# Attention sums over pairs of rounds added on GpSimd, a third buffer of exponentials, and four expert slots

## The chip, the cores and the metric

The kernel runs on one core of one Trainium2 chip. The metric is the device time of that core in microseconds (us); the kernel before is given as a median of 3 runs. The profile is one further execution with the hardware profiler on. Engines: TensorE (PE), its weight loads (PEld), VectorE (DVE), ScalarE (ACT), GpSimd (POOL), and SyncE (SP), which issues DMAs.

## The reference, cut to what matters

Two layers with a layer norm after each part: causal attention, a ternary FFN, a selective scan (Mamba), and a mixture of 64 experts. Two parts matter here.

```python
# attention: x (4, 1024, 512), 16 heads of 32
scores = einsum('bhqd,bhkd->bhqk', rope(q), rope(k)) / sqrt(32)
scores = where(causal, scores, min)
probs  = softmax(scores)                 # exp(.) / sum of exp(.)
attn   = einsum('bhqk,bhkd->bhqd', probs, v)
# experts: 64 experts, 64 rows each, D = 512, F = 192
h = silu(xg @ w1.T) * (xg @ v1.T);  y = h @ w2;  out.at[token].add(weight * y)
```

The kernel never forms `probs`. It keeps exponentials of shifted scores, multiplies them with the values into `o_acc` and with a matrix of ones into `l_acc` (the denominators, already spread over the 32 rows of a head), and multiplies `o_acc` by the reciprocal of `l_acc`.

## The kernel before, in words

The program is seven phases, one after the other with a barrier between: attention, FFN, front and scan of the Mamba layer, route, experts, final norm. The order of work on each engine is written out by hand and held together by semaphores that count.

**Attention.** For each of 4 batches there are 4 groups of 4 heads (`g`), and for each group two blocks of 512 queries (`qb`). The schedule repeats, for each group: projection A0 of group g+2, block qb 0, projection A1, block qb 1. Block 0 has 4 rounds (tiles of 128 keys), block 1 has 8: 12 rounds for each group, 16 groups, 32 blocks. On the diagonal a round's queries shrink: the widths are 512, 384, 256, 128 in block 0 and 512 (four times), 512, 384, 256, 128 in block 1. In round s (function `attend`, L431 onwards) TensorE computes the scores of round s+1, one head after the other (`scores`, L450), into three PSUM banks. ScalarE turns each into exponentials (L365), which go to one of two buffers, `probs[:, r % 2]`. Then TensorE multiplies the exponentials of round s with the values, and then with ones (`values`, L460, called twice); the second product raises `pv_done`, and only then may ScalarE write the exponentials of round s+2. Four heads stand side by side in the array, 32 columns each, and a product of 4 heads shows as 8 matmuls.

Between these lie the *pieces* (L420): plain scores for the next group, of which VectorE takes the row maxima (L540). `PIECES_IN` gives 0, 0, 0, 4 pieces to the rounds of block 0 and 5, 8, 8, 8, 8, 7, 0, 0 to those of block 1. `some(quarter)` issues a quarter of a round's pieces. After a block VectorE takes the reciprocal of `l_acc` into `rec` (L562) and multiplies (L564).

GpSimd rotates q and k of group g+2 during block 1 (`rotate`, L285: for each of q and k two products and a sum of 128x1024, then the low parts of both, L297) and then issues 8 DMAs that stack them (L199). ScalarE makes the high parts (`split`, L338) after the exponentials of step `HIGH_STEP` = 2. The last group of the last batch has no pieces and no rotation beside it, as nothing follows.

**Route and experts.** Expert weights come in pairs of experts, 2.36 MB each, in two DMAs (`load_slot`, L1642). There are `TURN` = 8 slots. The first two pairs (`EARLY` = 2) are loaded by SP during the route phase (L1751), the next six when the expert phase begins, and each later pair into its slot when the pair before in that slot is done (`down_done`, L2091 to L2093). For each of 32 pairs: GpSimd gathers rows (L2132), three pairs ahead; TensorE transposes them, multiplies with w1 and v1 (`widen`), with w2 (`narrow`, after the `widen` of the next pair but for the last of a turn); VectorE weighs; GpSimd adds the result into memory with a scatter (L2143), each of which waits for the one before. The route phase also clears half of the output accumulator from a tile of zeros of 576 columns, which GpSimd sets at its start (L1765, L1788).

Of the kernel before, what the change touches and what calls it, by code (L numbers as in the profile page):

```python
# [4 lines left out]
F32 = mybir.dt.float32  # L5
# [64 lines left out]
def attention_body(nc, x, xT, wqT, wkT, wvT, woT, cos, sin, x1, w1T, w2T, shared):  # L70
# [21 lines left out]
    HIGH_STEP = 2  # L92
# [49 lines left out]

    def score_of(b, ci, step, h):

        return (b * TURN_ROUNDS + round_of(ci, step)) * HG + h

    with ExitStack() as ctx:
# [17 lines left out]
        probs = sb("probs", [P, 2, HG, BANK])  # L165
        rec = sb("rec", [P, BANK])
# [17 lines left out]
        sc_full, exp_done, pv_done = sem("sc_full"), sem("exp_done"), sem("pv_done")  # L184
        rec_done, block_done = sem("rec_done"), sem("block_done")
# [78 lines left out]
        def _(pool):  # L264
# [20 lines left out]
            def rotate(b, j):  # L285
                for qk in range(2):
# [6 lines left out]
                    pool.tensor_tensor(raw[:, qk, :], raw[:, qk, :], swap[:, qk, :], ALU.add).then_inc(rotated, 1)  # L293
                for qk in range(2):
# [4 lines left out]

            def turn(b, last):  # L300
                for stage, i, u in schedule(last)[0]:
                    if stage == "A1":
                        rotate(b, i)

                        pool.wait_ge(pv_done, b * TURN_ROUNDS + (i - 1) * ROUNDS + 2)
                        pool.sem_inc(stackable, 1)
                        stack_part(pool, i, PARTS - 1, stacked_p)

            for j in range(2):
                rotate(0, j)  # L310
                pool.sem_inc(stackable, 1)
# [5 lines left out]
        def _(act):  # L317
# [32 lines left out]
            def turn(b, last):  # L350
                for stage, i, u in schedule(last)[0]:
# [4 lines left out]
                    if stage == "C":  # L356
                        g, more = i // QB, not (last and i // QB == GROUPS - 1)
                        for s, (qb, kt) in enumerate(STEPS[i % QB]):
                            r = b * TURN_ROUNDS + round_of(i, s)
                            q0 = max(0, kt * P - qb * BANK)  # L360

                            act.wait_ge(pv_done, r + 1)
                            for h in range(HG):
                                act.wait_ge(sc_full, score_of(b, i, s, h) + 1)
                                act.activation(probs[:, round_of(i, s) % 2, h, q0:], sc_T[score_of(b, i, s, h) % SC][:, q0:], ACT.Exp, scale=SCALE)\  # L365
# [24 lines left out]
        def _(pe):  # L390
# [41 lines left out]
            def attend(b, i, u, more):  # L432
# [23 lines left out]
                def values(s, acc, rows):  # L456
                    qb, kt = steps[s]
                    q0 = max(0, kt * P - qb * BANK)
                    for h in range(HG):
                        last = pe.matmul(acc[h * DH:(h + 1) * DH, q0:], rows(kt, h), probs[:, round_of(i, s) % 2, h, q0:],  # L460
                                         start=s == 0, stop=s == len(steps) - 1)
                    return last

                scores(0, range(HG))
                for s in range(len(steps)):
# [6 lines left out]
                    for q, heads in enumerate(((0, 1), (2,), (3,))):  # L472
# [1934 lines left out]
```

## Time and profile before

| | us |
|---|---|
| median of 3 runs | 4650.61 (4650.16 to 4652.99) |
| profiled execution, device time | 4660.54 |
| span of its trace | 4659.0 |
| attention, its steady part and output projections | about 100 to 1360 |
| route phase | about 3930 to 4225 |
| expert phase | about 4225 to 4578 |

Over the span PE is busy 85%, DVE 61%, ACT 49%, POOL 44%; mean granted clock 0.933 of full speed. Busy shares are means over phases with different limits, so a change in one phase has to be read from that phase alone.

### The profile page before, as it was taken

Reading aid. Unit: us, or ns where it says so; the run is one execution under the profiler, and the core shown is the slowest. Engines: PE = TensorE matmul, PEld = TensorE weight load, DVE = VectorE, ACT = ScalarE, POOL = GpSimd, SP = SyncE. Lnnn points to the kernel's source line nnn. Section 1 sums busy time; section 2 is a strip of 40 time slices with the busy share of each in tenths; the row PEclk is TensorE's granted clock in tenths of the full one; section 3 lists DMA queues with packets and bytes.
Section 4 is the critical chain, followed back from the end, with each engine's and each line's share of the span. In section 5 each row is a group of like instructions: output and inputs, shape, how many; then the busy total and the mean of one; then the engine's idle time right before and its main releaser. Section 6 shows DMA issues by size and latency. Waiting matters only on the chain. (4 is left out here: it accounts for less than half of the span.)

```text
span 4659.0 us, 59856 instructions
## 1 busy us (share of the span) xinstructions
PE 3979.2 (85%) x21463; PEld 2578.7 (55%) x21463; DVE 2853.4 (61%) x4125; ACT 2262.9 (49%) x4047; POOL 2060.0 (44%) x1028
## 2 busy tenths in 40 slices
PE   8999999999869999799999199999999996993661
PEld 4444444444427777665655077777777775781220
DVE  2553553553542222346877799999999997583115
ACT  1332332333332222325454399999999997331110
POOL 4331331321101122102222499999999996431230
PEclk8999999999979999999999599999999998996786
DMA  3122211221131101122222322322231212667986
GB/s 118 46 55 64 73 39 53 73 69 42 38 128 55 36 18 36 56 73 95 97 92 91 128 75 73 109 71 75 73 109 64 82 37 74 220 211 234 289 244 232
DMA packets 186696, 448.10 MB, mean 96 GB/s; under 512 B 18161, under 2 KB 19825, under 8 KB 185937
## 3 DMA queue, kind: packets, MB, share of 16 engines
q1 hardware_dynamic: 162432, 376.33, 24.6%
q0 software_dynamic: 19792, 60.19, 4.7%
q10 hardware_dynamic: 4224, 8.39, 0.5%
q8 instruction: 143, 2.34, 0.2%
q14 instruction: 105, 0.85, 0.1%
HBM read 266.31 MB, written 127.94 MB: 85 GB/s over the span
## 5 line engine op out<-in xcount | busy, mean ns | idle before, releaser
L1453 POOL TENSOR_TENSOR sc_hb<-sc_w,sc_b_all 128x2048 f32<-128x2048 f32 x256 | 1157.1, 4553 | 33.0 <-PE sc_turn L1525 17.0
L1487 ACT ACTIVATE sc_decay<-sc_dt,sc_a_neg 128x512 f32<-128x512 f32 x1024 | 824.2, 805 | 36.7 <-DVE sc_hb L1592 32.4
L1477 ACT ACTIVATE sc_h_T<-sc_turn,sc_c_col 128x512 f32<-128x512 f32 x1024 | 814.2, 795 | 2.8 <-PE sc_turn L1525 2.4
L1525 PE MATMUL sc_turn<-sc_ident,sc_hb 128*128 128x128 f32 x4096 | 659.7, 284 | 117.8 <-ACT sc_h_T L1477 54.8
L1525 PEld LDWEIGHTS sc_turn<-sc_ident,sc_hb 128*128 128x128 f32 x4096 | 441.8, 141 | 345.9 <-ACT sc_h_T L1477 220.7
L1592 DVE TENSOR_TENSOR_SCAN sc_hb<-sc_decay,sc_hb 128x512 f32<-128x512 f32 x512 | 602.5, 1214 | 12.1 <-POOL sc_hb L1453 5.0
L1592 DVE TENSOR_TENSOR_SCAN sc_hb<-sc_decay,sc_state,sc_hb 128x512 f32<-128x512 f32 x512 | 609.0, 1261 | 0.4 <-issue 0.3
L1531 PE MATMUL sc_y_acc<-sc_ident,sc_h_T 128*128 128x128 f32 x4096 | 598.6, 273 | 0.0
L365 ACT ACTIVATE at_probs<-at_sc_T 128x512 f32<-128x512 f32 (+3 forms) x768 | 329.3, 501 | 343.9 <-PE at_sc_T L453 285.6
L1531 PEld LDWEIGHTS sc_y_acc<-sc_ident,sc_h_T 128*128 128x128 f32 x4096 | 478.4, 141 | 0.1
L540 DVE TENSOR_REDUCE at_part_max<-at_misc 128x1 f32<-128x512 f32 (+3 forms) x512 | 277.0, 584 | 120.7 <-PE at_misc L423 71.4
L540 DVE TENSOR_REDUCE at_max_col<-at_misc 128x1 f32<-128x128 f32 (+3 forms) x256 | 119.9, 487 | 360.0 <-PE at_misc L423 357.6
L450 PE MATMUL at_sc_T<-at_q_st,at_k_st 97*128 97x512 f32 (+3 forms) x768 | 293.6, 428 | 39.6 <-ACT at_probs L365 27.3
L695 POOL TENSOR_TENSOR ff_hl<-ff_hid,ff_hh 128x512 fp32r<-128x512 f32 x88 | 113.5, 1290 | 466.6 <-ACT ff_hh L728 466.6
L289 POOL TENSOR_TENSOR shared<-shared,at_cos 128x1024 f32<-128x1024 f32 x32 | 75.9, 2371 | 549.0 <-DVE at_high L534 549.0
L851 DVE TENSOR_TENSOR ff_hid<-ff_up,ff_gate 128x512 f32<-128x512 f32 x88 | 60.8, 691 | 391.0 <-ACT ff_gate L723 391.0
L420 PE MATMUL at_misc<-at_k_st,at_q_st 96*128 96x512 f32 (+3 forms) x768 | 289.4, 430 | 1.8 <-DVE at_max_col L540 1.3
L1046 POOL TENSOR_SCALAR fr_series<-shared 128x512 f32<-128x512 f32 x56 | 55.1, 984 | 510.0 <-ACT shared L1112 318.0
L420 PEld LDWEIGHTS at_misc<-at_k_st,at_q_st 96*128 96x128 f32 x768 | 150.9, 200 | 174.9 <-issue 157.0
L400 PE MATMUL at_misc<-shared 128*128 128x512 f32 x512 | 231.0, 605 | 14.8 <-DMA shared<-in_xT 14.8
L1179 PE MATMUL fr_ring<-fr_xh,fr_wh 128*128 128x512 f32 x512 | 218.3, 426 | 22.2 <-ACTq L1133 16.3
L450 PEld LDWEIGHTS at_sc_T<-at_q_st,at_k_st 97*128 97x128 f32 x768 | 152.0, 200 | 122.4 <-ACT at_probs L365 67.2
(256 smaller groups left out, 6973.8 us busy)
## 6 DMA issues: line engine op xcount, KB each, us to landing
ex_w<-in_w SPq DMA_DIRECT2D x32, 1536.0 KB, 13.0
sc_b_all<-bc_d SPq DMA_DIRECT2D x32, 1024.0 KB, 12.3
ex_w<-in_w SPq DMA_DIRECT2D x32, 768.0 KB, 19.4
at_q_st<-at_high SPq DMA_DIRECT2D x128, 128.0 KB, 3.4
sz_d<-fr_sz SPq DMA_DIRECT2D x64, 256.0 KB, 2.0
xs_d<-fr_xs SPq DMA_DIRECT2D x64, 256.0 KB, 2.0
dt_d<-shared SPq DMA_DIRECT2D x64, 256.0 KB, 2.1
sc_dt<-dt_d SPq DMA_DIRECT2D x16, 1024.0 KB, 5.1
```

Source lines behind the costliest of these rows:

```text
L365: act.activation(probs[:, round_of(i, s) % 2, h, q0:], sc_T[score_of(b, i, s, h) % SC][:, q0:], ACT.Exp, scale=SCALE)\
L400: last = pe.matmul(misc[bank_of(b, u + qk)][:], (w_q, w_k)[qk][:, k, (j % GROUPS) * P:(j % GROUPS + 1) * P], x_T[:, k, half * BANK:(half + ...
L420: last = pe.matmul(bank[:, 0:nk], q_st[0:STACK, j % 2, h, qt * P:(qt + 1) * P], k_st[0:STACK, j % 2, h, k0:k0 + nk], start=True, stop=not ...
L450: last = pe.matmul(sc_T[score_of(b, i, s, h) % SC][:, q0:], k_st[:, g % 2, h, kt * P:(kt + 1) * P], q_st[:, g % 2, h, qb * BANK + q0:(qb + ...
L540: dve.tensor_reduce(dst, misc[bank_of(b, v)][:, 0:nk], AX, ALU.max).then_inc(misc_free[bank_of(b, v)], 1)
L1179: last = pe.matmul(ring[u % RING][:], w[:, k, col:col + P], part[:, k], start=k == 0 and w is wh and part is xh, stop=k == KD - 1 and w is wl)
L1453: pool.tensor_tensor(hb[:, n % STATE_SLOTS], w[:, i % 2], b_all[:, i // 2, n].unsqueeze(1).broadcast_to([P, GROUP, CHUNK]), ALU.mult)\
L1477: act.activation(h_T[:, (n * BLOCKS + k) % TURN_SLOTS], turn_b[k % 2][:], ACT.Copy, scale=c_col[:, i // 2, k, n:n + 1]).then_inc(h_T_done, 1)
L1487: act.activation(decay[c % 2][:], dt[:, i % 2, c], ACT.Exp, scale=a_neg[:, i % 2 * GROUP + c, n:n + 1]).then_inc(decay_done, 1)
L1525: last = pe.transpose(turn_b[k % 2][:, c], hb[:, n % STATE_SLOTS, c, k * P:(k + 1) * P], ident[:])
L1531: last = pe.matmul(y_acc[c][:, k * P:(k + 1) * P], h_T[:, (n * BLOCKS + k) % TURN_SLOTS, c], ident[:], start=False, stop=n == N_ST - 1 and ...
L1592: dve.tensor_tensor_scan(hb[:, n % STATE_SLOTS, c], decay[c % 2][:], hb[:, n % STATE_SLOTS, c], state[:, i % 2 * GROUP + c, n:n + 1] if i ...
```

## The change

Attention: one buffer more for the exponentials (`PROBS` = 3), and the products with ones for each two rounds instead of each one. GpSimd adds the exponentials of an odd step onto those of the even step before (`add_pair`), in place; TensorE multiplies that sum with ones (`sums`) two steps later, just ahead of `values`, and for the last pair at the end of the block. The rotation is split up between these additions, and `HIGH_STEP` is 4. The reciprocal goes straight into `out_T`. Experts: four slots, and none is loaded in the route phase. Route: the tile of zeros has 4096 columns, so that its DMA is contiguous. Cut to its core:

```diff
-    HIGH_STEP = 2
+    HIGH_STEP = 4
+    PROBS = 3
...
-        probs = sb("probs", [P, 2, HG, BANK])
-        rec = sb("rec", [P, BANK])
+        probs = sb("probs", [P, PROBS, HG, BANK])
...
+            def add_pair(b, i, s):
+                qb, kt = STEPS[i % QB][s + 1]
+                q0 = max(0, kt * P - qb * BANK)
+                r = round_no(b, i, s)
+                first, second = (probs[:, x % PROBS, :, q0:] for x in (r, r + 1))
+                pool.wait_ge(pv_done, r + 1 + 2)
+                pool.wait_ge(exp_done, (r + 2) * HG + HG)
+                pool.tensor_tensor(first, first, second, ALU.add).then_inc(pair_added, 1)
...
                     if stage == "A1":
-                        rotate(b, i)
-                        pool.wait_ge(pv_done, b * TURN_ROUNDS + (i - 1) * ROUNDS + 2)
-                        pool.sem_inc(stackable, 1)
-                        stack_part(pool, i, PARTS - 1, stacked_p)
+                        rotate(b, i, (0,))
+                    if stage == "C":
+                        j = i // QB + 2
+                        rotates = i % QB and not (last and j >= GROUPS)
+                        for s in range(0, len(STEPS[i % QB]), 2):
+                            add_pair(b, i, s)
+                            if rotates and s == 0:
+                                rotate(b, j, (1,))
+                            if rotates and s == 2:
+                                lower(b, j)
+                        if rotates:
+                            pool.wait_ge(pv_done, b * TURN_ROUNDS + (j - 1) * ROUNDS + 2)
+                            pool.sem_inc(stackable, 1)
+                            stack_part(pool, j, PARTS - 1, stacked_p)
...
-                            act.wait_ge(pv_done, r + 1)
+                            if r % 2 and r >= PROBS:
+                                act.wait_ge(ones_done, (r - PROBS) // 2 + 1)
+                            elif r >= PROBS:
+                                act.wait_ge(pair_added, (r - PROBS) // 2 + 1)
+                                act.wait_ge(pv_done, r - PROBS + 1 + 2)
...
+                def sums(s):
+                    qb, kt = steps[s]
+                    q0 = max(0, kt * P - qb * BANK)
+                    pe.wait_ge(pair_added, pair_no(b, i, s) + 1)
+                    for h in range(HG):
+                        last = pe.matmul(l_acc[h * DH:(h + 1) * DH, q0:], ones[:], probs[:, round_no(b, i, s) % PROBS, h, q0:],
+                                         start=s == 0, stop=s == len(steps) - 2)
+                    last.then_inc(ones_done, 1)
...
-                    for q, heads in enumerate(((0, 1), (2,), (3,))):
+                    for q, heads in enumerate(((0, 1), (2,))):
                         if s + 1 < len(steps):
                             scores(s + 1, heads)
-                        if q < 2:
-                            some(q)
+                        some(q)
+                    with_sums = s >= 2 and s % 2 == 0
+                    if with_sums:
+                        sums(s - 2)
+                    elif s + 1 < len(steps):
+                        scores(s + 1, (3,))
...
-                    values(s, o_acc, lambda kt, h: v_all[:, kt, (g * HG + h) * DH:(g * HG + h + 1) * DH])
+                    values(s)
+                    if with_sums:
+                        scores(s + 1, (3,))
                     some(2)
-                    values(s, l_acc, lambda kt, h: ones[:]).then_inc(pv_done, 1)
                     some(3)
+                    if s == len(steps) - 1:
+                        sums(s - 1)
...
-EARLY = 2
...
-                if b < EARLY:
-                    load_slot(sp, slots[b], w13, w2, b, slot_loaded)
...
-TURN = 8
+TURN = 4
...
+            for s in range(TURN):
+                load(0, s, True)
             with sp.Fori(1, PAIRS // TURN) as q:
                 for s in range(TURN):
-                    sp.wait_ge(down_done, q * TURN + s + 1)
-                    load_slot(sp, slots[s], w13, w2, q * TURN + s, w_loaded[s])
+                    load(q, s)
```

## Rows read from the trace of the kernel before

**Rows 1.** Busy time by stretch: length, PE, PEld, DVE, ACT, POOL busy, clock, DMA.

```profile
100.00:1360.00 1260.00, 1191.39 (x6464) 554.32 (x6464) 603.36 (x1014) 423.14 (x931) 318.08 (x224) 0.97 0.21 59
4226.00:4257.00 31.00, 1.48 (x5) 0.90 (x5) 12.31 (x32) 1.71 (x2) 4.99 (x10) 0.50 1.00 317
4269.00:4520.00 251.00, 167.56 (x723) 67.71 (x722) 34.05 (x98) 36.80 (x78) 71.19 (x95) 0.82 1.00 286
4520.00:4568.00 48.00, 35.82 (x190) 14.60 (x190) 8.68 (x25) 7.54 (x19) 19.38 (x25) 0.94 0.44 75
```

**Rows 2.** Timeline of PE in one block 1: start, us, operation, idle before.

```profile
197.57 1.06 PE L460 MATMUL at_o_acc<-at_probs,at_v_all 128*32 128x512 f32 x8
...
209.17 0.50 PE L450 MATMUL at_sc_T<-at_q_st,at_k_st 97*128 97x512 f32 x1 [1.06 <-ACT at_probs L365]
...
221.11 1.06 PE L460 MATMUL at_o_acc<-at_probs,at_v_all 128*32 128x512 f32 x8
...
230.38 0.64 PE L460 MATMUL at_o_acc<-at_probs,at_v_all 128*32 128x256 f32 x8
230.83 0.61 PE L460 MATMUL at_l_acc<-at_probs,at_ones 128*32 128x256 f32 x8
231.38 0.28 PE L429 MATMUL at_misc<-at_ident,at_max_col 128*32 128x128 f32 x1
...
232.17 4.13 PE L400 MATMUL at_misc<-shared 128*128 128x512 f32 x9
```

**Rows 3.** Timeline of PE in the block 0 that follows.

```profile
242.77 1.07 PE L460 MATMUL at_o_acc<-at_probs,at_v_all 128*32 128x512 f32 x8
243.65 1.04 PE L460 MATMUL at_l_acc<-at_probs,at_ones 128*32 128x512 f32 x8
244.62 0.39 PE L450 MATMUL at_sc_T<-at_q_st,at_k_st 97*128 97x256 f32 x1
...
251.74 7.09 PE L400 MATMUL at_misc<-shared 128*128 128x512 f32 x16
```

**Rows 4.** Timeline of ACT in the last group, exponentials.

```profile
1292.59 0.61 ACT L365 ACTIVATE at_probs<-at_sc_T 128x128 f32<-128x128 f32 x3 [1.44 <-PE at_sc_T L453]
...
1306.48 2.06 ACT L365 ACTIVATE at_probs<-at_sc_T 128x512 f32<-128x512 f32 x4 [1.47 <-PE at_sc_T L450]
```

**Rows 5.** Timeline of POOL beside the same block 1.

```profile
200.30 2.38 POOL L289 TENSOR_TENSOR shared<-shared,at_cos 128x1024 f32<-128x1024 f32 x1
...
207.50 4.68 POOL L297 TENSOR_TENSOR at_low<-shared,at_high 128x1024 fp32r<-128x1024 f32 x2
```

**Rows 6.** Page, costliest groups: a POOL addition in the scan phase.

```profile
L1453 POOL TENSOR_TENSOR sc_hb<-sc_w,sc_b_all 128x2048 f32<-128x2048 f32 x256 | 1157.1, 4553 | 33.0 <-PE sc_turn L1525 17.0
```

**Rows 7.** Groups of DVE instructions, 193.4 to 251.8 us: count, busy, mean ns.

```profile
L540 DVE TENSOR_REDUCE at_part_max<-at_misc 128x1 f32<-128x512 f32 (+3 forms) x32 | 17.3, 585 | 8.1 <-PE at_misc L423 4.8 <-PE at_misc L420 3.2
L540 DVE TENSOR_REDUCE at_max_col<-at_misc 128x1 f32<-128x128 f32 (+3 forms) x15 | 6.8, 473 | 17.8 <-PE at_misc L423 17.7
```

**Rows 8.** Timeline of SP, expert phase: weight loads of pairs 8 and 31.

```profile
4269.58 0.39 SPq L1644 DMA_DIRECT2D ex_w<-in_w  x1
...
4500.02 0.38 SPq L1644 DMA_DIRECT2D ex_w<-in_w  x1
```

**Rows 9.** Timeline of POOL: the last scatter.

```profile
4566.85 1.55 POOL L2143 DMA_INDIRECT acc_d<-ex_y,ex_put  x1 [4.08 <-DMA acc_d<-ex_y,ex_put]
```

**Rows 10.** The tiles of the expert weights: their DMAs.

```profile
DMA to landing us min/median/max: 7.7/17.8/35.8
```

**Rows 11.** Timeline of PE, start of the last group.

```profile
1280.61 0.79 PE L450 MATMUL at_sc_T<-at_q_st,at_k_st 97*128 97x512 f32 x1 [3.64 <-DMA at_q_st<-at_max_row]
```

**Rows 12.** Busy time by stretch, right after that wait.

```profile
1281.00:1289.00 8.00, 8.00 (x32) 3.26 (x31) 0.12 (x1) 4.35 (x8) 0.00 (x0) 0.50 0.94 382
```

**Rows 13.** Groups of POOL instructions in the route phase.

```profile
L1765 POOL MEMSET rt_zeros<- 128x576 f32 x1 | 0.6, 592 | 0.0
```

**Rows 14.** Timeline of ACT at the start of the route phase.

```profile
3944.95 0.63 ACT L1818 ACTIVATE rt_yh<-rt_yg 128x512 fp32r<-128x512 f32 x1 [10.48 <-DMA rt_yg<-yg_d]
```

More of the change, by code:

```diff
@@ L283, in _, with rotate @@
                 pool.sem_inc(stored[i], 16)
-            def rotate(b, j):
-                for qk in range(2):
+            def rotate(b, j, both=range(2)):
+                for qk in both:
                     n = (b * GROUPS + j) * 2 + qk
@@ L1747, in _ @@
             sp.dma_start(key_c[:], keys).then_inc(loaded, 16)
-            for b in range(B):
-                turn(b, first=b == 0, last=b == B - 1)
-                if b < EARLY:
-                    load_slot(sp, slots[b], w13, w2, b, slot_loaded)
+            turn(0, first=True)
+            with sp.Fori(1, B - 1) as b:
+                turn(b)
+            turn(B - 1, last=True)
             store_keys(B - 1, 0)
@@ L1786, in split @@
                 if h == HALVES - 1:
-                    pool.dma_start(second[b], zeros[:, 0:D].unsqueeze(1).broadcast_to([P, ZERO_ROWS, D])).then_inc(zeroed, 16)
+                    pool.dma_start(second[b], zeros[:]).then_inc(zeroed, 16)
             with pool.Fori(0, B - 1) as b:
@@ L2032 @@
 AHEAD = 3
-TURN = 8
+TURN = 4
 def expert_phase(nc, key_d, xw_d, w13, w2, acc_d):
-    with ExitStack() as outer:
-        slots = [expert_slot(nc, outer, s) for s in range(EARLY)]
-        route_body(*HELD.pop(), w13, w2, slots)
-        expert_body(nc, key_d, xw_d, w13, w2, acc_d, slots)
-def expert_body(nc, key_d, xw_d, w13, w2, acc_d, slots):
     with ExitStack() as ctx:
@@ L2058, in expert_body @@
         take, put = sb("take", [P, TURN], U32), sb("put", [P, TURN], U32)
-        slots = slots + [expert_slot(nc, ctx, s) for s in range(len(slots), TURN)]
+        w13_sb, w2_sb = sb("w13", [P, TURN, 2, KD, 2 * FF]), sb("w2", [FP, TURN, 2, FK, D])
         xg = sb("xg", [P, TURN, ROW])
@@ L2187, in widen @@
                         for i in range(2):
-                            last = pe.matmul(up[b][halves[i]], x_T[:, b, k, halves[i]], slots[s][0][:, i, k],
+                            last = pe.matmul(up[b][halves[i]], x_T[:, b, k, halves[i]], w13_sb[:, s, i, k],
                                              start=k == 0, stop=k == KD - 1)
@@ L2207, in narrow @@
                         for i in range(2):
-                            last = pe.matmul(down[b][halves[i]], h_T[:, b, k, halves[i]], slots[s][1][:, i, k],
+                            last = pe.matmul(down[b][halves[i]], h_T[:, b, k, halves[i]], w2_sb[:, s, i, k],
                                              start=k == 0, stop=k == FK - 1)
```

58 lines of the change are left out of this document (29 added, 29 removed).

## The prediction, made before the change was run

> **What bounds the kernel now.** I read three views, in this order. First the busy time by stretch, for each of the two phases touched. In attention TensorE is busy 1191 of 1260 us, POOL only 318, ScalarE 423 [rows 1]: TensorE sets the time, and work taken from it shortens the phase if nothing new makes it wait. In the expert phase TensorE is busy two thirds of the time, and the DMA engines are full, 1.00, from 4226 to 4520 us; then come 48 us at a share of 0.44, in which pairs already loaded are worked off [rows 1]. There the transfers set the pace, then the chain of pairs that is left. Second, the timelines, for what a product with ones costs where it stands and for what it would have to wait for [rows 2 to 5]. Third, the loads and the scatters of the expert phase [rows 8 to 10].
>
> **What leaves TensorE.** A product with ones of 512 columns holds the engine from 243.65 to 244.62, 0.97 us [rows 3]; one of 256 from 230.83 to 231.38, 0.55 [rows 2]. I take 0.76 for 384 and 0.34 for 128, from the line through these two. Block 1 has five of 512 and one of each other width: 4.85 + 0.76 + 0.55 + 0.34 = 6.5 us. Block 0 has one of each: 2.6 us. What comes back are products over pairs, as wide as the pair's first step. They stand directly beside a product with the values, where one of 512 takes 243.65 - 242.77 = 0.88 [rows 3] and one of 256 takes 230.83 - 230.38 = 0.45 [rows 2]. Block 1: 3 x 0.88 + 0.45 = 3.1; block 0: 0.88 + 0.45 = 1.3. The net is 3.4 and 1.3 us, 4.7 for each group. Moving the split of ScalarE from step 2 to step 4 takes away a wait of 1.06 us of TensorE for an exponential that stood behind it [rows 2]: 5.7 us, the ceiling, 92 us over 16 groups.
>
> **What GpSimd gets.** The trace has no such addition in attention. The nearest rows are the 128x2048 addition of the scan, 4.55 us [rows 6], and the 128x1024 products of the rotation, 2.38 [rows 5]: 2.2 to 2.3 ns a column. Four heads of 512, 384 and 128 columns are 2048, 1536 and 512: 4.55, 3.45 and 1.2 us. In block 1 its queue is rotation of q until 200.3, addition 1, rotation of k (7.2), addition 2, low parts (4.7), addition 3, addition 4. It would be free at 200.3 + 4.55 = 204.9, 212.1, 216.6, 221.3 and 224.8 us on the clock of the trace.
>
> When does TensorE ask? The third sum stands ahead of step 6, which began at 230.38 [rows 2]. By then five products of 512 and one of 384 are gone (5.6), the wait is gone (1.06), one score has moved behind (0.2), and two sums are added (1.8): it asks at about 225.1, and addition 3 ended at 224.8. The second sum stands ahead of step 4, which began at 221.11: minus 3.9, 1.06 and 0.4, plus 0.88 is 216.6, and addition 2 ends at 216.6. So both just fit, with no slack. The same walk for the exponentials: those of steps 3, 5 and 7 now start only when a sum is through, 2.06 us for four of 512 and 0.2 to 0.25 each for 128 [rows 4], and TensorE has pieces and scores to do meanwhile. At the end of the block there is no cover: from the third sum's end, the exponentials of step 7 (1.1), addition 4 (1.2 and some 0.2 of signals), the last sum. TensorE waits there 1.2 us more than now. Block 1 gives 3.4 + 1.06 - 1.2 = 3.2 us: it would end at 229.0 instead of 232.17.
>
> In block 0 rounds are short, there are no pieces until step 3, and the first addition has no cover: the values of step 0 leave the buffer at 243.7 [rows 3] and the addition (3.45, and 0.15 of signals) runs to 247.3. TensorE has four scores, the values of step 1 and three scores to do, 2.7 us, and asks at 246.4. That is 0.9 us, and the last addition costs 0.1. Block 0 gives 1.3 - 1.0 = 0.3 us.
>
> VectorE is the next in line: 47 maxima take 24.1 us, 0.51 each [rows 7], 4.1 us for 8 pieces, while the shortest round of TensorE falls to about 4.2 and pieces come in bursts of four against three banks. Bounds: 0 where the banks hold, 1.5 us for a group (0.3 in each of five rounds) where they don't. I take 0.5, nearer to the first, as the mean just fits. The sum for each group is 3.2 + 0.3 - 0.5 = 3.0 us, 45 us for the 15 groups with pieces. The last group has no pieces: two rounds of block 1 there last 7.0 us now, and the new ring of addition 4.55, sum 0.88, exponentials 2.06 and signals 0.4 takes 7.9. I count 1 us lost. Attention: 44 us gained. Bounds of this part: 0 (additions a quarter slower, below) and 92 (the ceiling).
>
> **The expert phase.** Pair by pair it goes at (4500.02 - 4269.58)/23 = 10.0 us [rows 8], with the DMA full. After the change four pairs (9.4 MB at 317 GB/s [rows 1], 30 us) are in at 4256; then the queue is empty until the first slot comes free, at 4269.6 [rows 8]. Pair 4, alone, lands after some 8 us (the shortest landing is 7.7 [rows 10]), at 4278, and 27 more at 10.0 give 4548 for the last, 28 us later than now (4520). But now some five pairs wait, loaded, when the loads end, and are worked off until the last scatter at 4566.85 [rows 9]; with four slots only one or two are left. If weights set the pace, the last pair needs some 12 us more: 4560, 7 us earlier than now. If the scatters, each behind the one before, keep their 10 us while the DMA is full, three to four are left at 4548 and go at some 5.7 each: 4571, 4 us later. I take 6 us lost, a little above both, as short queues must now and then run dry. The bound upwards is a rival below.
>
> **Priced at nothing.** The zeros cost 592 ns for 576 columns [rows 13], so an estimate of 4.2 for 4096; ScalarE needs the identity made after them, but goes on to a wait of 10.48 us for the first load of this phase [rows 14], which covers it. Without that cover it would be 3.6 us. The two early loads leave a phase that TensorE bounds, so nothing is gained there. The reciprocal writes elsewhere, same work.
>
> **The sum.** -44 + 6 = -38 us. The profiled execution would go from 4660.5 to 4622.5, its span from 4659.0 to 4621. The runs shown lie 9.9 us under it, so the median goes from 4650.6 to 4612.6; I say 4613.
>
> **Rivals.** (1) *The ceiling*: waits on GpSimd find cover everywhere. 92 - 6: 4565 us. For it: no engine but TensorE is over half busy in attention. Against: the two additions without slack and those without cover. (2) *GpSimd becomes the bound*: its additions here walk over strided rows of a tile of three buffers, and no row shows that. A quarter more on each adds 1.1, 1.1 and 0.9 before the third sum, 3 us for each group, and the 45 us are gone: 4656. (3) *Slower, four slots starve the experts*: one slot's round is its load, up to 35.8 us to landing [rows 10], and 12 us from weights to `down_done`; 48/4 = 12 us for a pair instead of 10.0, 62 us over 31 pairs. 4650.6 - 44 + 62 = 4669. It decides from 11.4 us for a pair. For it: loads take 17.8 us in the median even with eight slots. Against: that is what a full DMA shows with about two pairs in flight, and four slots keep two in flight. (4) *Slower, the clock*: TensorE's granted clock was 0.50, the lower of its two levels, for 8 us right after an idle time of 3.64 us, and a matmul then took 0.79 instead of 0.50 [rows 11, 12]. If the new waits of block 0 let it fall in each of 15 groups, 8 us at half clock cost 4 each: 60 us, 4673. Against: the waits worked out are 1.2 us at most, and in the whole of attention, with waits of 1.06 in it, the clock was 0.97 [rows 1].
>
> The Trainium skill speaks against the change: "GPSIMD Engine Reference", section "Engine selection", advises VectorE for an elementwise addition, as GpSimd takes about twice as long. Its price for GpSimd, 4497 ns for 2048 columns, agrees with the 4553 of the scan [rows 6]. By its 2293 ns for VectorE an estimate for the six additions of a group (8192 columns) is 9.2 us there; VectorE's maxima would wait behind them, and the sum would lose by that what the shorter additions save.
>
> **Chances.** Forecast 0.66 (4590 to 4635), ceiling 0.08, GpSimd bound 0.10, starved experts 0.11, clock 0.05. What a measurement can tell from no change is 0.2%, 9.3 us. Rival 2 is no change, the forecast and rival 1 faster, 3 and 4 slower: 0.74, 0.10, 0.16. The range goes from 4575, between forecast and ceiling, to 4660, which takes in rival 2 and the milder half of starvation.
>
> **What would show it.** In the profile after: products with ones x512 of 512 columns and x256 of 256 instead of x1536 in all; additions of POOL in attention at 4.5 us; TensorE's wait for POOL in attention, in total, near 16 x 2.2 = 35 us; exponentials no longer behind a split; the ending of attention 44 us earlier. In the expert phase: pairs still 10 us apart, a DMA gap near 4256 to 4270 shifted by the gain, the tail after the last load shorter than 48 us. It is wrong if POOL additions take over 5 us, if pairs are over 11 us apart, or if PEclk in attention falls below the 0.97 of now.

## The result, and the profile after

The changed kernel takes 4607.24 us (median of 4 runs, 4598.82 to 4613.27) against 4651.80 for the kernel before (4 runs, 4650.16 to 4656.14): a ratio of 0.9891, with a 95% interval of 0.9874 to 0.9908. It is 1.1% faster, 44.6 us; the forecast was 4613. Its profiled execution is its slowest, 4613.27 us with a span of 4611.7, against 4660.54 and 4659.0 before.

Three stretches of the two traces say where the time went. From the first product with the values to the last product with ones, attention went from 1208.6 to 1164.5 us: 44.1 less. From the load of the keys to the first load of the final norm, the expert phase went from 353.0 to 354.8. The other phases together gave 5 of the span's 47. So the gain is nearly all attention's.

First the page: the new group, and what waits in front of it. Columns: count, busy us, mean ns, idle before and its main releaser.

```profile
L318 POOL TENSOR_TENSOR at_probs<-at_probs 128x1536 f32<-128x1536 f32 (+1 forms) x96 | 297.4, 3098 | 472.1 <-PE at_o_acc L497 361.4
```

Its groups by shape, 100 to 1300 us, show what an addition over four strided rows costs:

```profile
L318 POOL TENSOR_TENSOR at_probs<-at_probs 128x2048 f32<-128x2048 f32 x32 | 146.5, 4579 | 22.8 <-PE at_o_acc L497 13.0 <-ACT at_probs L401 9.8
L318 POOL TENSOR_TENSOR at_probs<-at_probs 128x1536 f32<-128x1536 f32 x32 | 110.3, 3448 | 358.0 <-PE at_o_acc L497 348.3 <-ACT at_probs L401 8.6
...
L318 POOL TENSOR_TENSOR at_probs<-at_probs 128x512 f32<-128x512 f32 x32 | 40.5, 1266 | 91.2 <-ACT at_probs L401 91.2
```

That is 4.58, 3.45 and 1.27 us, the prices taken from [rows 6] (4.55, 3.45, 1.2): the strides cost nothing. Next the timeline of POOL beside the block 1 of [rows 5], which answers the walk of GpSimd's queue (start, duration, operation, idle before it):

```profile
196.25 4.58 POOL L318 TENSOR_TENSOR at_probs<-at_probs 128x2048 f32<-128x2048 f32 x1
...
207.99 4.58 POOL L318 TENSOR_TENSOR at_probs<-at_probs 128x2048 f32<-128x2048 f32 x1
212.53 4.69 POOL L307 TENSOR_TENSOR at_low<-shared,at_high 128x1024 fp32r<-128x1024 f32 x2
217.30 3.47 POOL L318 TENSOR_TENSOR at_probs<-at_probs 128x1536 f32<-128x1536 f32 x1
223.64 1.26 POOL L318 TENSOR_TENSOR at_probs<-at_probs 128x512 f32<-128x512 f32 x1 [2.87 <-ACT at_probs L401]
```

And TensorE in that block and in the block 0 behind it, the lines that answer [rows 2] and [rows 3]:

```profile
193.76 1.07 PE L497 MATMUL at_o_acc<-at_probs,at_v_all 128*32 128x512 f32 x8
194.76 0.62 PE L456 MATMUL at_misc<-at_k_st,at_q_st 96*128 96x512 f32 x2
...
212.76 1.06 PE L507 MATMUL at_l_acc<-at_probs,at_ones 128*32 128x512 f32 x8
213.64 1.04 PE L497 MATMUL at_o_acc<-at_probs,at_v_all 128*32 128x512 f32 x8
...
221.32 1.06 PE L507 MATMUL at_l_acc<-at_probs,at_ones 128*32 128x512 f32 x8
...
223.55 0.42 PE L497 MATMUL at_o_acc<-at_probs,at_v_all 128*32 128x128 f32 x8 [0.26 <-ACT at_probs L401]
224.96 0.64 PE L507 MATMUL at_l_acc<-at_probs,at_ones 128*32 128x256 f32 x8 [0.98 <-POOL at_probs L318]
225.53 7.13 PE L436 MATMUL at_misc<-shared 128*128 128x512 f32 x16
...
240.81 1.07 PE L507 MATMUL at_l_acc<-at_probs,at_ones 128*32 128x512 f32 x8 [0.72 <-POOL at_probs L318]
...
244.45 0.64 PE L507 MATMUL at_l_acc<-at_probs,at_ones 128*32 128x256 f32 x8 [0.19 <-POOL at_probs L318]
```

Addition 2 ends at 212.57 and the sum that needs it starts at 212.76 with no idle time shown; addition 3 ends at 220.77 and its sum starts at 221.32. The waits that are shown stand where no work covers them: 0.98 us at the end of block 1, 0.72 and 0.19 in block 0. From the first product with the values to the next projection block 1 takes 225.53 - 193.76 = 31.77 us; before it was 232.17 - 197.57 = 34.60 [rows 2].

One group (block 1 and block 0, with their projections) repeats with a period, read here as the distance of VectorE's reciprocals: 64.81 us before, 61.97 after. Busy time in one such period, before and then after (length, PE, PEld, DVE, ACT, POOL, clock, DMA):

```profile
171.00:235.81 64.81, 62.98 (x387) 30.06 (x386) 35.04 (x58) 24.80 (x55) 22.70 (x17) 1.00 0.30 82
```

```profile
171.00:232.97 61.97, 58.82 (x338) 28.87 (x337) 34.40 (x57) 24.66 (x56) 41.20 (x22) 1.00 0.30 85
```

TensorE sheds 62.98 - 58.82 = 4.16 us of busy time, but its idle time grows from 1.83 to 3.15. The period is 2.84 shorter. The list of waits of the attention phase names where the idle time stands. First after, then before (total us, times, longest):

```profile
PE at_l_acc L507 <- POOL at_probs L318: 31.7, 47, 1.6
...
PE at_sc_T L486 <- ACT at_probs L401: 13.7, 30, 1.6
```

```profile
PE at_sc_T L450 <- ACT at_probs L365: 27.3, 35, 1.6
```

A wait for POOL of 31.7 us is new, and the wait behind the split has halved. In the expert phase, the stretches that answer [rows 1], and the 10 us in which the DMA queue has run dry:

```profile
4210.00:4220.00 10.00, 8.82 (x44) 3.55 (x40) 0.92 (x4) 1.53 (x4) 0.00 (x0) 0.84 0.23 50
```

```profile
4221.00:4472.00 251.00, 168.05 (x754) 68.60 (x751) 34.61 (x103) 46.79 (x89) 75.13 (x100) 0.84 0.96 293
4472.00:4500.00 28.00, 21.15 (x90) 8.56 (x90) 4.03 (x12) 5.73 (x12) 9.01 (x12) 0.81 0.98 285
4500.00:4521.00 21.00, 12.14 (x64) 4.54 (x64) 3.17 (x7) 2.46 (x7) 5.80 (x7) 0.91 0.32 47
```

### The profile page after: what moved, and what is told of

Same layout as the page of the kernel before. It is cut to its first block and busy times, and to the rows that moved or that the text cites. A ratio compares the mean times of both kernels' runs of the same rounds, so it can differ in the third digit from the quotient of the medians.

```text
span 4611.7 us, 58698 instructions
## 1 busy us (share of the span) xinstructions
PE 3909.9 (85%) x20695; PEld 2557.9 (55%) x20695; DVE 2843.7 (62%) x4125; ACT 2272.3 (49%) x4055; POOL 2357.2 (51%) x1124
## 5 line engine op out<-in xcount | busy, mean ns | idle before, releaser
L318 POOL TENSOR_TENSOR at_probs<-at_probs 128x1536 f32<-128x1536 f32 (+1 forms) x96 | 297.4, 3098 | 472.1 <-PE at_o_acc L497 361.4
L486 PE MATMUL at_sc_T<-at_q_st,at_k_st 97*128 97x512 f32 (+3 forms) x768 | 298.1, 434 | 19.7 <-ACT at_probs L401 13.7
L1232 PE MATMUL fr_ring<-fr_xl,fr_wh 128*128 128x512 f32 x512 | 207.7, 406 | 0.0
```

The lines of the kernel that those rows point to most:

```text
L318: pool.tensor_tensor(first, first, second, ALU.add).then_inc(pair_added, 1)
L486: last = pe.matmul(sc_T[score_of(b, i, s, h) % SC][:, q0:], k_st[:, g % 2, h, kt * P:(kt + 1) * P], q_st[:, g % 2, h, qb * BANK + q0:(qb + ...
L1232: last = pe.matmul(ring[u % RING][:], w[:, k, col:col + P], part[:, k], start=k == 0 and w is wh and part is xh, stop=k == KD - 1 and w is wl)
```

## The experiments

Each was compared with the kernel before on the same chip; ratios are to that. "Attention" and "experts" are the two stretches above, in the profiled execution (before: 1208.6 and 353.0; after: 1164.5 and 354.8). "Base" says which kernel the edit was made to.

### Which half of the change

**attn_only.** Base: after, with the route and expert phases of before (eight slots, two early loads, small zeros).

> The attention part of the change alone; route and expert phases as in the kernel before (eight slots, two pairs loaded early). Theory: the whole gain is in attention, 44 us, and the expert part costs 2 us, so this runs 44 us under the kernel before (about 4607) and its attention ends 45 us earlier. Rival (the expert part helps, since the tail after the last load is shorter): this is slower than the changed kernel by 5 us or more, about 4612 or above. Rival (the expert part costs what the bytes say, 2 pairs and a gap, some 27 us): this reaches 4580.

4603.35 us, 0.988 [0.9842, 0.9918]; attention 1160.0, experts 348.4.

**experts_only.** Base: before, with the route and expert phases of after.

> The route and expert part of the change alone, on the attention of before: four slots, no early load, contiguous zeros. Theory: 0 to 6 us slower than before (4651 to 4657), pairs 9.7 to 10 us apart, last scatter 343 us after the first load. Rival (four slots starve): pairs over 11 us apart and 30 us or more slower. Rival (it helps): 5 us or more faster.

4643.96 us, 0.9977 [0.996, 0.9994]; attention 1206.7, experts 339.3. Attention alone carries the whole gain, its interval covering that of the full change. Four slots alone cost nothing; if anything they give.

**slots8.** Base: after.

```diff
-TURN = 4
+TURN = 8
```

> The changed kernel with eight slots instead of four, still without the early loads. Theory (the DMA engines and the chain of scatters set the pace, not the slots): no gap in the DMA after the first four pairs, a longer tail of loaded pairs, last scatter within 5 us of the changed kernel's, time within 0.2% of it (4598 to 4616). Rival (the gap of 12 us costs its length): 12 us faster than the changed kernel.

4637.45 us, 0.9961 [0.994, 0.9983]; in its profiled execution (4620.46 us) attention 1167.6, experts 355.6. There is no dry stretch at the start of the phase, the DMA share is 0.99 for 310 us, then 48 us at 0.41, as before [rows 1]; loads queue longer:

```profile
DMA to landing us min/median/max: 7.2/29.2/36.8
```

So both shapes of the phase are real, a gap with a short tail or no gap with a long one, and in these two traces they end alike. The timed runs say otherwise, and the expectation of 4598 to 4616 missed: the median is 34 us above that of attn_only on the same chip, with intervals that do not touch. The trace is of the second fastest of ten runs, and no stretch of it shows where the time went; the mean granted clock was 0.927 to 0.930 in all ten, against 0.931 to 0.934 in attn_only. Eight slots without the early loads are thus slower for a reason that stays open.

**after_again.** The changed kernel once more, as a neighbour for the last three experiments.

> The changed kernel, unaltered, for comparison on the same chip. Attention from the first product with values to the last with ones 1164 to 1168 us; 1.0 to 1.1% under the kernel before; its expert phase between 338 and 355 us, as it was in the four executions traced so far with the same expert code.

4610.69 us, 0.9917 [0.9892, 0.9942]; attention 1167.6, experts 343.1.

**direct_last_8early.** Base: direct_last (below), with the expert part of before.

> As direct_last, with the route and expert phases of the kernel before (eight slots, two pairs loaded early). On one chip with direct_last it settles what four slots cost or bring. Theory: no more than the scatter of the expert phase from one execution to the next, some 5 us either way in the medians. Rival (four slots bring something, as experts_only ran 0.2% under the kernel before): this is slower than direct_last by 8 us or more. Rival (they cost): faster by 8 us or more.

4589.56 us, 0.9869 [0.9845, 0.9894], beside 4590.33 for direct_last with four slots: 0.8 us between the two, on one chip. Experts 343.2 and 338.8. Over all traces of this study the phase took 338.7 to 362.5 us with four slots (9 traces of the same code) and 343.2 to 353.0 with eight slots and two early loads (4 traces). The expert part of the change, as a whole, is worth nothing that can be told; its parts (slots, early loads, zeros) were not run one by one, but for the slots in slots8.

### Which half of the attention gain

**high4.** Base: before.

```diff
-    HIGH_STEP = 2
+    HIGH_STEP = 4
```

> The kernel before with HIGH_STEP 4 instead of 2 and nothing else. Theory: the wait of 1.06 us of TensorE for an exponential behind the split goes in each of the 14 groups that rotate, 15 us faster (0.3%). Rival (the low parts and stacks come later and the wait only moves): within 0.1%.

4632.80 us, 0.9951 [0.9929, 0.9973]; attention 1184.8. One number brings 21 us in the timed runs. The period of a group falls from 64.81 to 63.50, and busy time says how much of that is idle time:

```profile
171.00:234.50 63.50, 62.74 (x386) 29.99 (x385) 35.07 (x57) 24.93 (x55) 22.79 (x16) 1.00 0.29 84
```

```profile
PE at_sc_T L450 <- ACT at_probs L365: 12.4, 21, 1.6
```

Its columns are those of the two rows above, and the second line is the wait. Idle is 0.76 here against 1.83 before, 1.07 less; the wait of 27.3 us has gone to 12.4, which over the 14 groups that rotate is 1.06 each. The other 0.24 of the 1.31 us is busy time (62.98 to 62.74), of which no line shows the cause. 1.31 us is about 18 over 14 groups; the rest of the 23.8 lies in one block of before that took 46.14 instead of 44.57, and around the output projections.

**after_high2.** Base: after.

```diff
-    HIGH_STEP = 4
+    HIGH_STEP = 2
```

> The changed kernel with HIGH_STEP 2 as before. The kernel before gained 24 us in attention from HIGH_STEP 4 alone. Theory (that gain and the one of the pairs add up): attention 15 to 30 us longer than in the changed kernel, as ScalarE now stands at step 2 waiting for the rotation of k, which here comes after an addition and so 4 us later still. Rival (the gain of HIGH_STEP is contained in that of the pairs): within 5 us.

4746.42 us, 1.0193 [1.0166, 1.022]; attention 1292.9. This was taken for a repeat of high4 with the sign turned, and it is another thing: 9.7 us for each regular block 1 (52.19 against 42.47). The timeline of ACT:

```profile
217.92 1.06 ACT L372 ACTIVATE at_high<-shared 128x1024 fp32r<-128x1024 f32 x1 [8.31 <-POOL shared L302]
218.88 2.06 ACT L401 ACTIVATE at_probs<-at_sc_T 128x512 f32<-128x512 f32 x4
```

GpSimd now rotates k behind addition 1. A split at step 2 comes ahead of it, ScalarE stands for 8.31 us, and the exponentials of the next step stand behind it. Of the 128 us of attention 52 are longer busy time of TensorE, at a lower clock (the last section). In the changed kernel the step of the split and the place of the rotation belong together; the one is cheap only with the other.

### What the additions cost

**tiny_add.** Base: after. The additions cover 8 columns of each head, so the sums of the odd steps are left out; the waits and their order stay.

```diff
-                pool.tensor_tensor(first, first, second, ALU.add).then_inc(pair_added, 1)
+                pool.tensor_tensor(first[:, :, 0:8], first[:, :, 0:8], second[:, :, 0:8], ALU.add).then_inc(pair_added, 1)
```

> The changed kernel with each addition on GpSimd cut to 8 columns of each head, so the denominators are not the reference's; all waits and the products stay. It shows what the length of the additions costs. Theory: TensorE waits for POOL 32 us in the changed kernel (in block 0 and at the ends of blocks), of which the ends keep the time of the exponentials; 25 to 35 us faster than the changed kernel. Rival (the waits are hidden by what TensorE would wait for anyway, the exponentials of odd steps or the maxima of VectorE): less than 10 us.

4581.16 us, 0.9843 [0.9806, 0.988]; attention 1137.6, 27 below the changed kernel, and no wait of PE for POOL is left in the list. The period is about 60.5 us (41.3 and 18.7 to 20.1):

```profile
171.00:231.50 60.50, 58.76 (x338) 28.86 (x337) 34.30 (x57) 24.55 (x56) 24.20 (x22) 1.00 0.30 86
```

PE is as busy as after (58.76 against 58.82), so the 1.5 us of difference are idle time (3.15 to 1.74), and they are what the length of the additions costs a group. Another 0.98 of idle time, against the 0.76 of high4, is still there with additions of almost no length. It also bounds what any faster adder could bring in this order of work: some 27 us.

**pool_later.** Base: after. A spare product ahead of each of the 96 additions, behind its waits; forecast at 0.95 us, it took 1.03, 99.3 us in all.

```diff
                 pool.wait_ge(exp_done, (r + 2) * HG + HG)
+                pool.tensor_tensor(spare[:], cos_t[:, 0:400], sin_t[:, 0:400], ALU.mult)
                 pool.tensor_tensor(first, first, second, ALU.add).then_inc(pair_added, 1)
```

> The changed kernel with a spare product of 128x400 on GpSimd (some 0.95 us, by the 2.3 ns a column of the rotation) ahead of each of the 96 additions. Theory (additions 2 and 3 of block 1 end just as TensorE asks, addition 1 of block 0 later than it asks, the last ones have slack for none): TensorE waits longer by 2.8 us in block 1 (three additions in a row on one busy queue) plus 0.95 in block 0; the spare product ahead of the last additions runs while they wait and costs nothing. 45 to 55 us slower than the changed kernel. Rival (there is slack in block 1 after all): only block 0 pays, 15 us.

4707.51 us, 1.0127 [1.0081, 1.0173]; attention 1255.8, 91 above the changed kernel, where 45 to 55 had been expected. The expectation let the last additions absorb theirs: the spare work had been thought of as ahead of the waits, and it stands behind them. In the list of waits PE's own wait for POOL grew from 31.7 to 108.2 us, by 76.5 of the 99.3; the rest of the 91 is time at a lower clock, as TensorE's busy time in attention grew by 18 us with the same products (the last section). So most of each delay came back as a wait, and no addition has much slack. The line:

```profile
PE at_l_acc L509 <- POOL at_probs L320: 108.2, 68, 2.6
```

**direct_last.** Base: after. The last two steps of each block are not added; TensorE multiplies each with ones itself, right behind its product with the values.

```diff
+    def direct(r):
+        return r % ROUNDS in (2, 3, 10, 11)
...
                         for s in range(0, len(STEPS[i % QB]), 2):
-                            add_pair(b, i, s)
+                            if s < len(STEPS[i % QB]) - 2:
+                                add_pair(b, i, s)
...
                     values(s)
+                    if s >= len(steps) - 2:
+                        sums(s)
...
-                    if s == len(steps) - 1:
-                        sums(s - 1)
```

> The changed kernel, but the last pair of each block (widths 256 and 128) isn't added on GpSimd: TensorE multiplies both with ones at once, right behind their products with the values. It adds 0.3 us of products and takes away the end of block that waits for exponentials, addition and sum one after the other (1.41 us from 223.55 to 224.96 in the changed kernel). Theory: each of 32 blocks ends 1.0 to 1.3 us earlier: 32 to 40 us faster than the changed kernel. Rival (the next block's start is set by the reciprocal or the row maxima): under 10 us.

4590.33 us, 0.987 [0.9843, 0.9898], the fastest version together with direct_last_8early; 20 us below after_again on the same chip. Attention is 1152.2, so 12 to 15 of it is there and not the 32 to 40 expected; the rest of the 20 is the expert phase (338.8 against 343.1). The end of block 1, and then block 0:

```profile
221.55 0.61 PE L522 MATMUL at_l_acc<-at_probs,at_ones 128*32 128x256 f32 x8
...
223.11 0.40 PE L522 MATMUL at_l_acc<-at_probs,at_ones 128*32 128x128 f32 x8
223.44 7.13 PE L449 MATMUL at_misc<-shared 128*128 128x512 f32 x16
...
238.72 1.06 PE L522 MATMUL at_l_acc<-at_probs,at_ones 128*32 128x512 f32 x8 [0.72 <-POOL at_probs L327]
...
241.43 0.33 PE L469 MATMUL at_misc<-at_k_st,at_q_st 96*128 96x128 f32 x1 [0.45 <-DMA at_k_st<-at_low]
```

Block 1 is 1.7 us shorter (40.8 against 42.47): its uncovered last addition is gone. Block 0 is 0.5 longer (about 20.0 against 19.5). Its end had waited only 0.19 us for POOL, since pieces cover it; the 0.72 at its first sum stays; and now a piece comes early enough to wait 0.45 us for the DMA that stacks k. The edit pays in block 1 alone; direct sums there only were not run.

### Another engine, another order

**dve_add.** Base: after, with `add_pair` on VectorE, behind the maxima of the odd step.

```diff
-                            add_pair(b, i, s)
...
+                            if s % 2:
+                                add_pair(b, i, s - 1)
```

> The changed kernel with the additions on VectorE instead of GpSimd, each after the maxima of its pair's second step. An estimate from the rule of the Trainium skill for VectorE (2293 ns for 2048 columns): six additions of a group take 9.2 us there. Theory: VectorE is at 85% beside the pieces, so its maxima and the additions delay each other and TensorE waits for banks; block 0 gains some 1.5 us, block 1 loses 2 to 5: 0 to 50 us slower than the changed kernel. Rival (the shorter addition wins): up to 30 us faster.

4846.14 us, 1.0395 [1.0348, 1.0441]; attention 1404.4, 240 above the changed kernel, where 0 to 50 had been expected. An addition stands in VectorE's queue in order, and waits there for TensorE's product with the values and for exponentials (49.7 us), with maxima behind it that free TensorE's three banks:

```profile
PE at_misc L445 <- DVE at_part_max L582: 98.4, 45, 3.8
...
DVE at_probs L591 <- PE at_o_acc L486: 213.2, 17, 33.1
```

TensorE's idle time explains 134 of the 240 us: beside the 98.4 (3.8 in the changed kernel) it waits 55.5 for sums (31.7) and 19.8 for row maxima (1.1). The other 106 are longer busy time, 1191 us against 1085 for the same products, at a mean granted clock of 0.87 in attention instead of 0.97. The expectation had no such term. The additions were also longer than their columns say, and so was GpSimd's work beside them (groups of DVE, then of POOL):

```profile
L591 DVE TENSOR_TENSOR at_probs<-at_probs 128x2048 f32<-128x2048 f32 x31 | 105.7, 3410 | 2.1 <-PE at_o_acc L486 2.1
...
L591 DVE TENSOR_TENSOR at_probs<-at_probs 128x1536 f32<-128x1536 f32 x31 | 54.4, 1754 | 211.1 <-PE at_o_acc L486 211.1
```

```profile
L307 POOL TENSOR_TENSOR at_low<-shared,at_high 128x1024 fp32r<-128x1024 f32 x28 | 94.4, 3393 | 180.2 <-ACT at_high L361 180.2
```

**pieces.** Base: after. The pieces are spread more evenly, two into the rounds that lack cover.

```diff
-    PIECES_IN = [0, 0, 0, 4, 5, 8, 8, 8, 8, 7, 0, 0]
+    PIECES_IN = [0, 0, 4, 4, 4, 7, 7, 7, 7, 6, 2, 0]
```

> The changed kernel with the pieces spread otherwise over the rounds: 0, 0, 4, 4 and 4, 7, 7, 7, 7, 6, 2, 0 instead of 0, 0, 0, 4 and 5, 8, 8, 8, 8, 7, 0, 0. Theory: two pieces stand ahead of the first sum of block 0 and cover its wait of 0.7 us, two stand in step 6 and cover part of the wait at the end, and shorter rounds lessen VectorE's bursts: 10 to 20 us faster. Rival (the second and third sums of block 1 are asked for earlier and wait instead, the queue of GpSimd being full): within 5 us.

4660.72 us, 1.0018 [0.9996, 1.0041]; attention 1221.4, 57 above the changed kernel where 10 to 20 below was expected. Block 1 hardly changed (42.4 to 42.9, once 44.1); block 0 grew by 2.3 to 6.5 us. The waits and the line in block 0:

```profile
PE at_misc L465 <- DVE at_max_col L599: 22.7, 16, 1.4
PE at_misc L456 <- DMA at_k_st<-at_low: 20.9, 11, 3.1
```

```profile
248.87 0.47 PE L456 MATMUL at_misc<-at_k_st,at_q_st 96*128 96x128 f32 x1 [2.35 <-DMA at_k_st<-at_low]
...
250.20 1.94 PE L507 MATMUL at_l_acc<-at_probs,at_ones 128*32 128x512 f32 x8
```

The first line is the group's row maxima, which TensorE transposes in round 10: with two pieces in that round the last of them come later (1.1 us of this wait in the changed kernel). The second belongs to block 0, whose pieces need the stacked q and k of the next group. In the changed kernel SP issues those DMAs in five groups of four, 2.5 to 3.9 us each; the first and the last:

```profile
223.67 2.70 SPq L228 DMA_DIRECT2D at_q_st<-at_max_row  x4
...
236.67 2.51 SPq L208 DMA_DIRECT2D at_k_st<-at_low  x4
```

Their issue ends at 239.2, when round 2 of block 0 begins, and their data land later still. The pieces of round 3, from 242.48, show no wait for them; a piece in round 2 waits. So the three zeros at the block's start are a due time, and what looks like an empty round without cover can't take this work. What the 1.94 us product shows besides (1.06 elsewhere) is told below.

## Why the prediction held, and where it did not

**What bounds it** held. TensorE sets the pace of attention, the page's gain is there, and the expert phase moved by less than its own scatter.

**Prices on GpSimd, and the walk of its queue** held. The additions were forecast to end 204.9, 216.6 and (third) 224.8 on the old clock. Counted from block 1's first product with the values (197.57 before, 193.76 after) that is 7.3, 19.0 and 27.2; measured 7.1, 18.8 and 27.0. "No slack" is what pool_later bears out: most of the delays came back as waits, 76.5 of 99.3 us. One slip stands in the walk: its own terms put the third sum at 225.3 and not 225.1, which on the same count is 27.7 after that first product; the sum started at 27.6 (221.32).

**The split, 1.06 us a group**, was right as idle time (1.07 in high4) and too small as time: 1.31, with 0.24 of busy time. The forecast also counted it in 15 groups, where only 14 rotate; in the third group of the last batch high4 gained nothing (37.55 before, 37.53). 14 x 1.31 = 18 us, and high4's whole 21 us in the timed runs are nearly half of the gain. It owes nothing to the additions.

**What leaves TensorE, 4.7 us a group**, is the term that was mis-sized. Its busy time in a period fell by 4.16 (62.98 to 58.82), 0.24 of it by the split and 3.92 by the pairs; counted by products it is 4.0. A product with the values takes 0.88 when a product with ones stands behind it [rows 3] and 1.00 when it stands alone (193.76 to 194.76 after). The forecast subtracted products with ones, 0.97 each, though in block 0 the two stood side by side, and left the remaining product at its short price. Counted start to start, block 0 went from (1.85 + 1.43 + 1.00 + 0.35 + 0.35) = 4.98 to (1.00 + 0.78 + 0.88 + 0.58 + 0.36 + 0.57) = 4.17: 0.8 and not 1.3. Block 1, counted in the same way, went from 13.1 to 9.9: 3.2 and not 3.4.

**The uncovered waits, 1.2 + 1.0 us**, were a little too large for those that were named: 0.98 at the end of block 1, 0.72 + 0.19 in block 0, and 31.7 us over the phase where 35 was forecast. tiny_add prices the length of the additions at 1.5 us a group; the other 0.98 that the pairs add to the idle time was not traced to one wait. As the products of block 0 were taken too high and the waits nearly right, block 0's gain of 0.3 was in fact 0.08 (8.89 us from its first product with the values to the next projection, 8.97 before).

**VectorE's banks, 0.5 us a group**: its wait, an idle time of 3.8 us before the pieces over the whole phase, is 0.25 a group. Also too large.

Together the pairs brought 63.50 - 61.97 = 1.53 us a group: 3.92 less work and 2.39 more idle time (0.76 to 3.15). 4.7 - 2.7 = 2.0 was forecast, and the split brought 0.25 more than forecast: 2.84 against 3.0. The group came out right because terms that were off pulled in opposite directions, which is luck in part. The third buffer was not run without the additions; TensorE's wait for exponentials is 13.7 us with it and 12.4 in high4 without, so no line shows a gain of its own.

**The last group** was forecast to lose 1 us and lost 3.3 (its two blocks 17.78 and 27.26 before, 18.51 and 29.81 after). The ring of addition, sum and exponentials was counted once at a round's length, and it has three waits in the last block alone. The timeline of PE there:

```profile
1266.24 1.07 PE L507 MATMUL at_l_acc<-at_probs,at_ones 128*32 128x512 f32 x8 [1.58 <-POOL at_probs L318]
...
1272.77 1.07 PE L507 MATMUL at_l_acc<-at_probs,at_ones 128*32 128x512 f32 x8 [1.36 <-POOL at_probs L318]
...
1276.41 0.64 PE L507 MATMUL at_l_acc<-at_probs,at_ones 128*32 128x256 f32 x8 [0.98 <-POOL at_probs L318]
```

With tiny_add the same block takes 24.61 us, so the additions cost 5.2 in it: these 3.9, and a stretch of lower clock (below).

The 44 for attention was still met, and that is luck: 15 x 2.84 less 3.3 is 39.3, and some 5 us of the 44.1 lie outside the regular group. They are the disturbed block of before (46.14), the block 0 of the third group of the last batch (20.89 before, 18.20 after, but 19.58 in after_again), and the stretches between batches, which differ from trace to trace.

**The expert phase, 6 us lost**, can't be confirmed. Its mechanism was as told: the dry stretch (share 0.23 from 4210 to 4220), the first reload at 4220.7 (4269.6 [rows 8] less the shift of 48), pairs 9.7 us apart, the transfers ending at 4500 (forecast 4548 less 48), a tail of 21 us in the place of 48. But the size, 1.8 in the first pair of traces, is smaller than the scatter of the phase, and direct_last against direct_last_8early puts it at nothing. The forecast had worked out two cases, 7 us earlier and 4 later, and then taken a loss beyond both; the last scatter starts at 4520.51, which is 1.7 later on the old clock. The step was over-sized by all of its 6 us, as far as these runs can tell.

**The rivals.** The ceiling fell with tiny_add: even with additions that cost nothing, attention is 71 us shorter than before, not 92. GpSimd as the bound fell with the 4.58 us. Starved experts fell: 9.7 us a pair, where 11.4 was the point from which it decides. The clock: over 100 to 1300 us the granted clock is 0.96 after, just under the mark of 0.97 that the prediction set, but these 1200 us now reach past the end of attention. Over attention's own stretch it is 0.97 in both (113 to 1322 before, 113 to 1277 after). The regular group shows 1.00, so the new waits of block 0 do not lower it. What is lower stands at the start of the last group, as in [rows 12]: 0.67 over 20 us and then 0.61 over 8, where before the same stretches had 0.76 and 0.88. With tiny_add they have 0.67 and 0.85:

```profile
1231.00:1251.00 20.00, 18.35 (x88) 8.25 (x87) 5.51 (x4) 9.98 (x23) 4.71 (x2) 0.67 0.77 311
```

**The other engine.** The prediction weighed the advice of the Trainium skill ("GPSIMD Engine Reference", "Engine selection") to add on VectorE. On this kernel dve_add lost 240 us of attention. The advice is about one instruction, and there it is right: 1754 ns for 1536 columns against 3448. Here the place in the queue decided, with the time at a lower clock that came with the waits. The prediction had the maxima wait behind the additions and put the loss at what the shorter additions save; tiny_add leaves 27 us for that, and the loss was some nine times as much.

## What to carry to other kernels

When a product is taken away from beside another, price the pair before and the single one after, each start to start, as the neighbour can get dearer. Price the removal of a wait by the whole period too: here the idle time fell by the gap's length, 1.06 us, and the period by 1.31. Before work moves to another engine, ask what is in order behind it there: an engine at half its time that no one waits for (GpSimd) beat one that is about twice as fast and has TensorE's buffers behind it (VectorE). Test the one-line part of a change by itself: it was nearly half of the gain.

## What the runs showed of the hardware

**VectorE and GpSimd hold each other up.** In dve_add an addition of 2048 columns took 4.04 us while a GpSimd sum of 128x1024 that had started 0.47 us ahead of it was under way, and 3.01 beside GpSimd's low parts; those two took 6.74 instead of 4.69 us. The lines, DVE and POOL:

```profile
220.05 4.04 DVE L591 TENSOR_TENSOR at_probs<-at_probs 128x2048 f32<-128x2048 f32 x1
...
236.81 3.01 DVE L591 TENSOR_TENSOR at_probs<-at_probs 128x2048 f32<-128x2048 f32 x1
```

```profile
219.58 2.35 POOL L302 TENSOR_TENSOR shared<-shared,at_high 128x1024 f32<-128x1024 f32 x1
235.28 6.74 POOL L307 TENSOR_TENSOR at_low<-shared,at_high 128x1024 fp32r<-128x1024 f32 x2 [13.35 <-ACT at_high L361]
```

4.04 less the 1.88 that GpSimd's sum still ran is 2.16 us, and 6.74 - 4.69 is 2.05: each waited about as long as the other's instruction, rather than both running slower. In the second pair, with 2.35 for one low part as an estimate (half of 4.69), 3.01 less the 0.82 that it still ran is 2.19. The Trainium skill ("SBUF — State Buffer", "SBUF: two separate sides") describes the ports that VectorE and GpSimd share as a lock held for a whole instruction when VectorE has two inputs in SBUF; the trace agrees. The 2293 ns that the prediction quoted from the other page is near the 2.16; the mean in this kernel was 3410.

**A short wait can cost the clock too.** In pool_later the wait of TensorE for an addition was 1.75 us, and the product behind it took 1.91 us instead of 1.06; the granted clock was 1.00 in the 6 us from 216, in which TensorE was busy throughout, and 0.79 over the 8 us from 224. In pieces the product behind a wait of 2.35 took 1.94; the clock was 1.00 from 240 to 248 and 0.50, the lower level, from 250 to 258. The waits of 0.98 in the changed kernel show nothing of it (the period is at 1.00), nor does that of 1.58 in its last group (the product behind it takes 1.07). Over the whole of attention the same products kept TensorE busy for 1085 us at a mean clock of 0.97 in the changed kernel, 1103 at 0.95 in pool_later, 1102 at 0.94 in pieces, 1137 at 0.92 in after_high2 and 1191 at 0.87 in dve_add. That the waits brought the clock down there is read from lines like the two above, and no run took the waits away alone. The forecast's rival of the clock had only a wait of 3.64 us to go by [rows 11].

**The expert phase scatters.** The same code took 338.7 to 362.5 us in nine traces, with the DMA full. An effect of a few us there can't be read from one trace each.
